# Last phase of a three-phase graph kernel: tokens transposed by DMA instead of TensorE, g2 folded into W1

### What does this kernel compute?

```python
def _ffn_ref(hidden_states, g1, b1, g2, b2, ..., W1, bf1, W2, bf2):
    ...
    h = hidden_states + merged                 # attention or mix, phases 1 and 2
    n2 = _ln(h, g2, b2)                        # (h - mean) * rsqrt(var + 1e-5) * g2 + b2, over D = 384
    ffn = gelu(n2 @ W1 + bf1, approximate=False) @ W2 + bf2     # W1 384x1536, W2 1536x384
    return h + ffn                             # and the result is x + this
# x: 128 graphs x 64 nodes x 384, float32; 8192 tokens in all
```

### What was edited?

TensorE's transposes in the last phase, their identity matrix and their PSUM bank go. The normalised tokens stay in natural order, ScalarE makes the high fp16 part and VectorE the low fp16 part (four pieces of 128x384 each, in chunks 6 and 7), and SyncE issues eight transposing DMA transfers a step, from SBUF to SBUF: one for the high and one for the low part of each of the four tiles. The first matmul of a step waits for all eight. g2 multiplies the rows of W1 as it is split, rather than the tokens, and the bias that b2 gives through W1 is made by 36 float32 matmuls of one column right after W1 has landed, where 108 fp16 ones stood after the split of W1. SyncE's order in a step is now: store of the step before, the eight transposes for the next step, loads for the step after that.

```diff
-        ident = a.sb("ident", [P, P], F32)
...
-        gsc = a.sb("g_scaled", [P, KC], F32)
+        gws = a.sb("g_w_scale", [P, KC], F32)
...
+        znh, znl = a.sb("z_high", [P, TILES, D], F16), a.sb("z_low", [P, TILES, D], F16)
...
-        zT_ps = a.ps("zT_ps", [P, TOK])
...
+        ZT = 16 * 2 * TILES
+        Z_UP = TOP / Z_MAX
...
         @block.sync
...
+            def turn(s):
+
+                reach(sp, u_done, FC * (s.i - 1))
+                for t in range(TILES):
+                    c = slice(P * t, P * t + P)
+                    sp.wait_ge(zl_done, TILES * s.i + t + 1)
+                    carry(sp)
+                    sp.dma_start_transpose(out=zh[:, s.par, :, c], in_=znh[:, t, :]).then_inc(zT_in, 16)
+                    sp.dma_start_transpose(out=zl[:, s.par, :, c], in_=znl[:, t, :]).then_inc(zT_in, 16)
+
             def body(s):
 
-                if s.b >= 0 and s.b + 2 < STEPS:
+                nx, before = s.plus(1), s.plus(-1)
+                if s.b >= 1:
+                    sp.wait_ge(out_done, TILES * s.i)
+                    sp.dma_start(out_v[before.i], outb[:, before.par]).then_inc(out_st[before.par], 16)
+                if nx.b < STEPS:
+                    turn(nx)
+                if s.b + 2 < STEPS:
                     sp.wait_ge(base_done, TILES * (s.i + 1))
                     sp.dma_start(hin[:, s.par], h_v[s.i + 2]).then_inc(h_in[s.par], 16)
                     sp.dma_start(xin[:, s.par], x1_v[s.i + 2]).then_inc(x_in[s.par], 16)
-                if s.b >= 1:
-                    before = s.plus(-1)
-                    sp.wait_ge(out_done, TILES * s.i)
-                    sp.dma_start(out_v[before.i], outb[:, before.par]).then_inc(out_st[before.par], 16)
-
+
+            turn(Step(0, 0))
             run_steps(sp, body, FIRST, LOOP, LOOPS, LAST)
...
         @block.scalar
...
-            def zT_high(s, k):
-                act.wait_ge(zT_done, KC * s.i + k + 1)
-                s_.activation(zh[:, s.par, k, :], zT_ps[:], ACT.Copy, scale=gsc[:, k:k + 1]).then_inc(zTh_done, 1)
+            def z_high(s, t):
+                act.wait_ge(z_done, TILES * s.i + t + 1)
+                if t == 0:
+                    reach(act, zT_in, ZT * s.i)
+                s_.activation(znh[:, t, :], z[:, t, :], ACT.Copy, scale=Z_UP).then_inc(zh_done, 1)
...
-                    if norm and TURN <= c < TURN + KC:
-                        zT_high(nx, c - TURN)
+                    if norm and c in (TURN, TURN + 1):
+                        z_high(nx, 2 * (c - TURN))
+                        z_high(nx, 2 * (c - TURN) + 1)
...
             first = Step(0, 0)
             for t in range(TILES):
                 normalise(first, t)
+            for t in range(TILES):
+                z_high(first, t)
+            act.wait_ge(scales_done, 1)
             for k in range(KC):
-                act.wait_ge(scales_done, 1)
-                s_.activation(w1h[:, k, :], w1s[:, k, :], ACT.Copy, scale=wsc[:, 0:1]).then_inc(wh_done, 1)
-                act.wait_ge(scales_done, 2)
-                zT_high(first, k)
+                s_.activation(w1h[:, k, :], w1s[:, k, :], ACT.Copy, scale=gws[:, k:k + 1]).then_inc(wh_done, 1)
...
         @block.vector
...
-            def zT_low(s, k):
-                dve.wait_ge(zTh_done, KC * s.i + k + 1)
-                v.scalar_tensor_tensor(out=zl[:, s.par, k, :], in0=zT_ps[:], scalar=gsc[:, k:k + 1],
-                                       in1=zh[:, s.par, k, :], op0=ALU.mult, op1=ALU.subtract).then_inc(zTl_done, 1)
+            def z_low(s, t):
+                dve.wait_ge(zh_done, TILES * s.i + t + 1)
+                v.scalar_tensor_tensor(out=znl[:, t, :], in0=z[:, t, :], scalar=Z_UP, in1=znh[:, t, :],
+                                       op0=ALU.mult, op1=ALU.subtract).then_inc(zl_done, 1)
...
-                    if norm and TURN <= c < TURN + KC:
-                        zT_low(nx, c - TURN)
+                    if norm and c in (TURN, TURN + 1):
+                        z_low(nx, 2 * (c - TURN))
+                        z_low(nx, 2 * (c - TURN) + 1)
...
+            link(v.tensor_scalar(wsc[:, 0:1], rec5[:, TOP_W1:TOP_W1 + 1], W_TOP, None, ALU.mult))
+
+            v.tensor_scalar(gws[:], gcol[:], rec5[:, TOP_G:TOP_G + 1], wsc[:, 0:1], ALU.mult, ALU.mult)\
                 .then_inc(scales_done, 1)
+            for t in range(TILES):
+                z_low(first, t)
...
+            dve.wait_ge(bias_done, 1)
+            v.tensor_tensor(ubias[:], y_ps[0][:, 0:FC], fcol[:], ALU.add).then_inc(ubias_done, 1)
+            dve.wait_ge(scales_done, 1)
             for k in range(KC):
                 dve.wait_ge(wh_done, k + 1)
-                v.scalar_tensor_tensor(out=w1l[:, k, :], in0=w1s[:, k, :], scalar=wsc[:, 0:1], in1=w1h[:, k, :],
+                v.scalar_tensor_tensor(out=w1l[:, k, :], in0=w1s[:, k, :], scalar=gws[:, k:k + 1], in1=w1h[:, k, :],
                                        op0=ALU.mult, op1=ALU.subtract).then_inc(wl_done, 1)
-                zT_low(first, k)
...
         @block.tensor
...
-            def zT(s, k):
-                if k == 0:
-                    pe.wait_ge(z_done, TILES * (s.i + 1))
-                reach(pe, zTl_done, KC * s.i + k)
-                for t in range(TILES):
-                    last = nc.tensor.transpose(zT_ps[:, P * t:P * t + P], z[:, t, P * k:P * k + P], ident[:])
-                last.then_inc(zT_done, 1)
-
             def first(s, c):
 
                 if c == 0:
-                    pe.wait_ge(zTl_done, KC * (s.i + 1))
+                    pe.wait_ge(zT_in, ZT * (s.i + 1))
...
-                    if norm and TURN <= c < TURN + KC:
-                        zT(nx, c - TURN)
...
-            pe.wait_ge(bsplit_done, 1)
-            pe.wait_ge(wl_done, KC)
+            pe.wait_ge(w_in[0], 16 * WP)
+            pe.wait_ge(col_in, 48)
             for c in range(FC):
                 f = slice(P * c, P * c + P)
                 for k in range(KC):
-                    mm(y_ps[0][:, c:c + 1], w1h[:, k, f], bh[:, k:k + 1], start=k == 0, stop=False)
-                    mm(y_ps[0][:, c:c + 1], w1l[:, k, f], bh[:, k:k + 1], start=False, stop=False)
-                    last = mm(y_ps[0][:, c:c + 1], w1h[:, k, f], bl[:, k:k + 1], start=False, stop=k == KC - 1)
+                    last = mm(y_ps[0][:, c:c + 1], w1s[:, k, f], bcol[:, k:k + 1], start=k == 0, stop=k == KC - 1)
             last.then_inc(bias_done, 1)
+            pe.wait_ge(wl_done, KC)
             run_steps(pe, body, FIRST, LOOP, LOOPS, LAST)
```

More of the change, by code:

```diff
@@ L722, in _, with mlp_phase @@
             all_steps(body, FIRST, LAST)
-def mlp_phase(nc, h, x1, g2, b2, w1, bf1, w2, bf2, ident_in, out):
+def mlp_phase(nc, h, x1, g2, b2, w1, bf1, w2, bf2, out):
     with ExitStack() as ctx:
@@ L751, in mlp_phase @@
         wsc = a.sb("w_scale", [P, 2], F32)
-        gsc = a.sb("g_scaled", [P, KC], F32)
-        bsc = a.sb("b_scale", [P, 1], F32)
-        bh, bl = a.sb("b2_high", [P, KC], F16), a.sb("b2_low", [P, KC], F16)
+        gws = a.sb("g_w_scale", [P, KC], F32)
         ub = a.sb("u_bound", [P, 2], F32)
@@ L757, in mlp_phase @@
         us = a.sb("u_scale", [P, 1], F32)
-        bs = a.sb("bias_scale", [P, 1], F32)
         os_ = a.sb("out_scale", [P, 1], F32)
@@ L783, in mlp_phase @@
         const_set, tops_done, topall_done = sem("const_set"), sem("tops_done"), sem("topall_done")
-        chain, scales_done, bsplit_done = sem("chain"), sem("scales_done"), sem("bsplit_done")
+        chain, scales_done = sem("chain"), sem("scales_done")
         wh_done, wl_done, bias_done, ubias_done = sem("wh_done"), sem("wl_done"), sem("bias_done"), sem("ubias_done")
@@ L788, in mlp_phase @@
             sem("bn_done"), sem("stats_done"), sem("pool_chain"), sem("rstd_done"))
-        z_done, zT_done, zTh_done, zTl_done = sem("z_done"), sem("zT_done"), sem("zTh_done"), sem("zTl_done")
+        z_done, zh_done, zl_done, zT_in = sem("z_done"), sem("zh_done"), sem("zl_done"), sem("zT_in")
         sum_done, base_done = sem("sum_done"), sem("base_done")
@@ L809, in _ @@
                 sp.dma_start(w2s[:, part(k), :], w2_v[:, part(k), :]).then_inc(w_in[1], 16)
-            sp.dma_start(ident[:], ident_in).then_inc(row_in, 16)
             sp.dma_start(frow[:], row(bf2).to_broadcast([P, D])).then_inc(row_in, 16)
@@ L866, in normalise @@
                     act.wait_ge(rstd_done, s.i + 1)
-                    reach(act, zT_done, KC * s.i)
+                    reach(act, zl_done, TILES * s.i)
                 s_.activation(z[:, t, :], hin[:, s.par, t, :], ACT.Identity, bias=nmr[:, t:t + 1],
                               scale=rstd[:, t:t + 1]).then_inc(z_done, 1)
-            def zT_high(s, k):
-                act.wait_ge(zT_done, KC * s.i + k + 1)
-                s_.activation(zh[:, s.par, k, :], zT_ps[:], ACT.Copy, scale=gsc[:, k:k + 1]).then_inc(zTh_done, 1)
+            def z_high(s, t):
[3 more added lines that the diff above has]
```

(49 more changed lines are left out.)

### Where does the old version spend its time?

One profiled execution on the slowest core, in us unless ns is written; L12 is line 12 of the kernel. 1 busy time (PEld: TensorE's weight loads), 2 busy tenths in 40 slices (PEclk: granted clock), 3 DMA queues, 4 the chain that ended last, 5 costly groups with the idle time before them and its releaser, 6 DMA issues. The chain is left out here.

```text
span 1965.6 us, 51154 instructions
## 1 busy us (share of the span) xinstructions
PE 1807.3 (92%) x22162; PEld 1100.0 (56%) x22162; DVE 1220.6 (62%) x2535; ACT 772.5 (39%) x1242; POOL 409.5 (21%) x473
## 2 busy tenths in 40 slices
PE   5999999999847999999999938999999999999999
PEld 2666666666524666656666624555555555555554
DVE  5777777777657666676766537555555555555554
ACT  3454555545325454554545314222222222222221
POOL 3566656566421010101001000000000000000000
PEclk9999999999858999999999978999999999999999
DMA  3112121121040121211111050111111111111100
GB/s 105 56 46 73 46 73 59 59 68 34 35 139 17 34 66 34 64 36 43 56 34 50 18 168 33 39 59 53 56 57 56 50 48 48 48 48 48 49 17 33
DMA packets 88954, 105.77 MB, mean 54 GB/s; under 512 B 25651, under 2 KB 88246, under 8 KB 88758
## 3 DMA queue, kind: packets, MB, share of 16 engines
q1 hardware_dynamic: 88758, 102.87, 16.2%
HBM read 65.11 MB, written 37.75 MB: 52 GB/s over the span
## 5 line engine op out<-in xcount | busy, mean ns | idle before, releaser
L885 ACT ACTIVATE mlp_act<-mlp_u_ps,mlp_u_bias,mlp_u_scale 128x512 f32<-128x512 f32 x192 | 149.3, 777 | 519.0 <-PE mlp_u_ps L1074 519.0
L963 DVE TENSOR_SCALAR mlp_act_high<-mlp_act,mlp_act_scale 128x512 f16<-128x512 f32 x192 | 93.3, 486 | 357.5 <-ACT mlp_act L885 271.2
L1091 PE MATMUL mlp_y_ps<-mlp_w_high,mlp_act_high 128*128 128x384 f16 x768 | 250.4, 326 | 1.3 <-DVE mlp_w_low L955 1.3
L1093 PE MATMUL mlp_y_ps<-mlp_w_high,mlp_act_low 128*128 128x384 f16 x768 | 250.4, 326 | 0.0
L1092 PE MATMUL mlp_y_ps<-mlp_w_low,mlp_act_high 128*128 128x384 f16 x768 | 250.4, 326 | 0.0
L1073 PE MATMUL mlp_u_ps<-mlp_zT_low,mlp_w_high 128*128 128x512 f16 x576 | 219.3, 381 | 0.0
L1072 PE MATMUL mlp_u_ps<-mlp_zT_high,mlp_w_high 128*128 128x512 f16 x576 | 219.3, 381 | 0.0
L1074 PE MATMUL mlp_u_ps<-mlp_zT_high,mlp_w_low 128*128 128x512 f16 x576 | 219.1, 380 | 0.0
L965 DVE SCALAR_TENSOR_TENSOR mlp_act_low<-mlp_act,mlp_act_scale,mlp_act_high 128x512 f16<-128x512 f32 x192 | 144.3, 751 | 6.9
L840 POOL TENSOR_SCALAR mlp_minus_mean<-mlp_mean_var 128x4 f32<-128x4 f32 x16 | 3.7, 234 | 660.8 <-DVE mlp_mean_var L928 660.8
L278 POOL TENSOR_TENSOR gnn_scores<-gnn_scores,gnn_row_max 128x768 f32<-128x768 f32 x64 | 94.3, 1474 | 167.7 <-DVE gnn_row_max L477 167.7
(11 more groups left out here) (347 smaller groups left out, 4860.1 us busy)
## 6 DMA issues: line engine op xcount, KB each, us to landing
gnn_x_in<-in_x_dram SPq DMA_DIRECT2D x16, 768.0 KB, 4.6
x_dram<-gnn_x_out SPq DMA_DIRECT2D x16, 768.0 KB, 4.8
mix_x_in<-x_dram SPq DMA_DIRECT2D x16, 768.0 KB, 6.2
h_dram<-mix_h_out SPq DMA_DIRECT2D x16, 768.0 KB, 4.3
mlp_h_in<-h_dram SPq DMA_DIRECT2D x16, 768.0 KB, 4.5
mlp_x_in<-x_dram SPq DMA_DIRECT2D x16, 768.0 KB, 7.0
out_dram<-mlp_out SPq DMA_DIRECT2D x16, 768.0 KB, 8.2
mlp_w_staging<-in_L_ffn_W_dram SPq DMA_DIRECT2D x6, 768.0 KB, 8.6
```

Source lines behind the costliest of these rows:

```text
L885: s_.activation(act32[:, c % 2, :], u_ps[c % BANKS][:], ACT.Gelu, bias=ubias[:, c:c + 1], scale=us[:, 0:1]).then_inc(gelu_done, 1)
L1091: mm(y, ah[:, c % RING, tk], w2h[:, c, :], start=c == 0, stop=False)
L1093: last = mm(y, al[:, c % RING, tk], w2h[:, c, :], start=False, stop=c == FC - 1)
```

### How fast was the old version?

| what | value |
|---|---|
| median of 3 runs | 1967.73 us (1966.77 to 1968.95) |
| the profiled execution's own time | 1967.39 us |
| its span in the profile | 1965.6 us |
| TensorE matmul busy, whole span | 1807.3 us (92%) |
| VectorE / ScalarE / GpSimd busy | 62% / 39% / 21% |
| one step of the last phase, 1263.40 to 1311.42 us | 48.02 us; TensorE busy 48.02, VectorE 24.93, ScalarE 13.56 |
| granted TensorE clock in that step | 1.00 |
| share of DMA engines busy in that step | 0.15, 50 GB/s |

### What was predicted before the run?

The prediction took TensorE to bound the last phase, busy for all of each 48.02 us step. It summed 1967.7 - 19.8 (turns removed) - 2 (start of the phase) = 1946 us, range 1941 to 1972.

### Faster or slower?

New time over old: 0.9909, so faster.

The kernel after takes 1948.53 us (median of 6 runs, 1944.97 to 1950.85); the kernel before took 1965.32 us beside it (median of 6 runs, 1963.11 to 1968.95). The two medians are 16.8 us apart. The ratio, worked out over all these runs, is 0.9909, with a 95% interval of 0.9896 to 0.9923; of 1965.32 us that is 17.9 us less (15.1 to 20.4). The profiled execution took 1950.85 us, with a span of 1949.1 us.

What follows compares the result with a forecast made beforehand.

Steps and rivals of the forecast that it cites:

- this term: Last-phase loop: removing three turns of 0.44 us from TensorE's chain gives 1.32 us a step, 19.8 us over 15 steps.
- the transfers fit: Each loop step: eight 96 KB transposing transfers land within 17 us, about 2 us each in a row; held with some doubt.
- The route to a slower kernel: Loop: transposing transfers costing 3 us one after the other end too late, giving about 2048 us; chance of slower 0.27.
- price for such a stall: Loop, if transfers land late: TensorE stands 6.7 us in each of 15 steps.
- The step that failed: Start of the last phase: bias matmuls, 1187.15 to 1190.17, leave the path; 2 us gained.

### Why was the prediction right, and where it was wrong?

**What the time came from.** TensorE set the pace of the last phase: one step took 48.02 us and TensorE was busy for all of it at a granted clock of 1.00. The turns of the tokens, twelve float32 transposes a step, were 1.31 us of that. With them gone a step takes 46.70 us, and 15 steps give 19.65 us between the first and the last y matmul (759.92 us before, 740.27 after). This is the main cause of the measured gain of 17.9 us (15.1 to 20.4). With the twelve transposes put back into a bank that nothing reads, beside the transfers, the step measured 48.02 us again and the same stretch 759.92 us. The prediction had this term as 19.8 us, right in cause and size.

**That the transfers fit.** The prediction gave each of eight transfers of 96 KB about 2 us in a row and doubted whether a transposing one would keep to that. In a step that the trace shows, seven of the eight held SyncE's queue for 1.18 to 1.26 us and one for 1.92 us; they land 2.3 to 2.4 us after issue (medians), so the last is there about 5 us before the next step asks. The route to a slower kernel was real, only not reached: with each transfer issued twice, sixteen a step, TensorE stood 4.47 us, the step measured 53.65 us and the kernel 2059.8 us. The prediction's price for such a stall was the time that TensorE stands, and that left out one part: for the 4 us behind the stand the clock was at 0.50, and with it a step lost 2.5 us more.

**What holds the transfers back.** It is the issue and not the DMA engines, which were busy for 0.32 of the time while the eight went out and for 0.35 while sixteen did. At 1.2 us of issue for 96 KB no more than about 80 GB/s goes out in a row, while the plain load of 768 KB lands in 4.8 us, which is over 160 GB/s with its latency included. The Trainium skill, in "Advanced Engine Details and Errata", section "X-Bar Transpose (TRN2)", says that transposing DMAs are as fast as regular ones. Transfers of 96 KB issued one by one do not bear that out; what a transposing transfer of 768 KB would take, no run here shows. The Trainium skill's page "DMA: Bandwidth & Descriptors", section "Issuing engines are not separate DMA queues", calls the time that a sequencer spends on starting a DMA usually small beside the DMA itself; here it is half of it, 1.2 of 2.4 us.

**The step that failed: the start of the phase.** The prediction said that the bias matmuls leave the path at the start of the phase, and took 2 us gained. They did not leave it; they got onto it at an earlier place, and the start lost 1.74 us (29.01 us from the landing of W1 to the first y before, 30.75 us after). The 36 float32 matmuls of one column took 15.53 us in 72 passes of 0.216 us, with TensorE busy all the time at a granted clock of 0.50, where the 108 fp16 ones had taken 3.02 us at the same clock. VectorE, in program order, had to add their result before it could split W1, and stood 5.4 us for it. The prediction had neither a term for these matmuls nor one for the engine that waits for them.

It also had no term for the eight transfers of step 0. With VectorE's sum moved behind the split, the first y came 29.49 us after the landing of W1, 1.26 us sooner than in the kernel as changed, but still 0.48 us later than in the kernel before. The first u matmul was then released by the last transfer of step 0, which landed 3.8 us after VectorE had finished W1's low parts. So two things hold the start, the bias first and the transfers 1.2 us behind it, and moving the bias alone does not bring the start ahead of where it was. An estimate from the same trace: W1's low parts ended 15.9 us after the landing of W1, so with both out of the way the first u could come up to 3.5 us sooner than its 19.53 us in the kernel before. Whether the start gets shorter with the bias matmuls in fp16 again, or with the first transfers issued sooner, was not tried.

**The sum.** 19.65 us gained in the loop less 1.74 us lost at the start is 17.9 us. That lies within the measured 15.1 to 20.4; that it meets the middle of it to the tenth is chance, as the medians are 16.8 us apart. The spans of the two profiled executions differ by 16.5 us. The 1.4 us between that and the sum are where the last phase began (SyncE's first issue at 1157.31 before, 1158.08 after), when W1 landed after that (13.3 and 13.8 us), which differ from run to run, and 0.2 us behind the last y.

**Where luck helped.** The forecast of 1946 us came within 2.5 us of the 1948.53 measured, though its gain of 21.8 us is 3.9 us above the 17.9 measured. The kernel before, at 1967.7 us when the forecast was made, came to 1965.32 us over the six runs, and that hid 2.4 us of the miss. The error at the start, 2 us gained forecast and 1.74 us lost, makes 3.7 of the 3.9 us by which the gain was missed; it is small beside the 19.65 us of the loop, so it hardly shows in the total.

### What carries over to other kernels?

Where one engine is busy for every microsecond of a loop step, as TensorE was here, work moved off it was worth its time in full, because what replaced it landed before it was asked for. So compare the issue time of the transfers, in a row, with the room between their input and their first reader. Where that room ran out here, 4.47 us of standing cost 6.95 us a step, since the clock fell too. Work "moved off the path" in a setup still has a reader in some engine's program order; size it and find the reader, and put the reader's instruction behind what does not need it.

### What did the runs show of the hardware that was not expected?

- A transposing transfer from SBUF to SBUF of 128x384 fp16 held SyncE's queue for 1.18 to 1.26 us in 113 of 120 cases and for 1.91 to 2.26 us in seven, where in the same loop a plain one of 768 KB held it 0.38 to 0.58 us. At the start of the phase, though, a plain load of 1.5 KB also held it for 2.00 us. Doubling the number of transposing transfers left issue (1.2 to 1.3 us for most) and landing (2.4 us) unchanged, with the DMA engines a third busy.
- A float32 matmul of one column cost 0.43 us in two passes, 15.53 us for 36 of them, five times the 3.02 us of 108 fp16 ones, both at a granted clock of 0.50. Weight loads were busy for 15.43 of the 15.53 us. The clock stayed at 0.50 through all of them although TensorE was busy throughout.
- The store of 768 KB lands in 3.6 us now and took 8.2 us before. Before, it was issued within 1 us of two loads of the same size; now it goes out alone. That this is the reason was not tested. TensorE was not waiting for it in either kernel.
